# A transformer layer on eight cores: the weight sums of a seven-product scheme move to VectorE

### Which function is being tuned?

```python
def layer(x):
    x = x + layernorm(attn(layernorm(x)))          # causal attention, Wq Wk Wv Wo with biases
    x = x + layernorm(ffn(layernorm(x)))
    return x

def ffn(x):
    gate = x @ (w_gate / 127).T
    up = x @ (w_up / 127).T
    return (silu(gate) * up) @ (w_down / 127).T
```

### What was edited?

1. The weight sums go from GpSimd to VectorE. A new order of the blocks in memory (a11, a22, a12, a21, in place of a11, a12, a21, a22) lets two of them be one instruction: three instructions for sums and two for differences per chunk, so three semaphore counts (`NSUM`) in place of five.
2. ScalarE copies a step's second bank before the silu of the step before, not after it.
3. The last three chunks, not two, go half by half. With it the loads of `s_wd` groups 1 and 2 come one step earlier, and the reload of x1 waits for group 2 of these.
4. Loads are spread: of the plain chunks' weights one is issued earlier (at `scale` 22), and two stand under other events; raw weights of chunks 4 and 5 are loaded seven and six gu steps earlier, into other buffers, and the first eight `s_wd` loads take other places and times.

```diff
-ST_ORDER = ([(hc, pr) for hc in range(4, NHC - 2) for pr in range(2)]
-            + [(hc, pr) for pr in range(2) for hc in range(NHC - 2, NHC)])
+ST_ORDER = ([(hc, pr) for hc in range(4, NHC - 3) for pr in range(2)]
+            + [(hc, pr) for pr in range(2) for hc in range(NHC - 3, NHC)])
...
-NSUM = 5
+NSUM = 3
+SUM_AT = {ST_FIRST[_hc - 2] + 1: _hc for _hc in range(7, NHC)}
+DIFF_AT = {ST_FIRST[_hc - 1]: _hc for _hc in range(7, NHC)}
...
-    s_wr = [sbuf("s_wr0", 2048, BF16, "wv"), sbuf("s_wr1", 2048, BF16, "wv", 4096),
+    s_wr = [sbuf("s_wr0", 2048, BF16, "xs"), sbuf("s_wr1", 2048, BF16, "xs", 4096),
...
-        [("xs", 2048 * k) for k in range(8)]
+        [("xs", 8192 + 2048 * k) for k in range(4)] + [("wv", 2048 * k) for k in range(4)]
... ScalarE, in a step
                 act.copy(s_m3[e][:], bank(b0)).then_inc(m_mc, 1)
+                act.wait_ge(m_sp, 7 * n_ + 2)
+                act.copy(s_m4[e][:], bank(b0 + 1)).then_inc(m_mc, 1)
                 if n_ >= 1:
                     silu11(n_ - 1)
-                act.wait_ge(m_sp, 7 * n_ + 2)
-                act.copy(s_m4[e][:], bank(b0 + 1)).then_inc(m_mc, 1)
... VectorE
+        def w_sums(hc):
+            k = (hc - 4) % 3
+            v.wait_ge(m_gs[k], 16 * ((hc - 4) // 3 + 1))
+            v.tensor_tensor(s_wn[k][:, 0:1024], s_wr[k][:, 0:1024], s_wr[k][:, 1024:2048],
+                            ALU.add).then_inc(m_ws, 1)
+            v.tensor_tensor(s_wn[k][:, 1024:1536], s_wr[k][:, 0:512], s_wr[k][:, 512:1024],
+                            ALU.add).then_inc(m_ws, 1)
+        def w_differences(hc):
+            k = (hc - 4) % 3
+            v.wait_ge(m_ws, NSUM * (hc - 4) + 2)
+            v.tensor_tensor(s_wr[k][:, 1024:1536], s_wr[k][:, 1024:1536], s_wr[k][:, 512:1024], ALU.subtract)
+            v.tensor_tensor(s_wr[k][:, 1536:2048], s_wr[k][:, 1536:2048], s_wr[k][:, 0:512],
+                            ALU.subtract).then_inc(m_ws, 1)
... VectorE, in gu
+                if k == 11:
+                    w_sums(4)
+                    w_differences(4)
+                if k == 15:
+                    w_sums(5)
+                    w_differences(5)
... VectorE, in a step
                 if n_ == 0:
+                    w_sums(6)
+                    w_differences(6)
...
                 v.tensor_tensor(h_at(hc, lo + 512, 512), s_stg[:, 512 * e:512 * (e + 1)], s_m1[e][:],
                                 ALU.mult).then_inc(m_hs, 1)
+                if n_ in SUM_AT:
+                    w_sums(SUM_AT[n_])
+                if n_ in DIFF_AT:
+                    w_differences(DIFF_AT[n_])
                 v.wait_ge(m_s11, n_ + 1)
... GpSimd (its w_sums and their calls are gone)
+            elif ev == ("scale", 22):
+                g.wait_ge(m_ve, 2 * NJ)
+                gu_load(2)
+            elif ev == ("scale", 28):
+                gu_load(3)
+            elif ev == ("scale", 29):
+                g.wait_ge(m_sc, PER_PAIR * (ND - 1))
+                gu_load(0)
             elif ev == ("scale", 27):
...
                 for j in range(8):
                     x_again(j)
-                g.wait_ge(m_ve, 2 * NJ)
-                gu_load(2)
-                gu_load(3)
-                g.wait_ge(m_sc, PER_PAIR * (ND - 1))
-                gu_load(0)
...
-                if 3 <= k < 7:
-                    wd_load()
+                    raw_load(4)
+                if k == 4:
+                    raw_load(5)
+                if k in (5, 6, 7, 8):
                     wd_load()
                 if k == 10:
                     g.wait_ge(m_op, 2 * NJ)
-                    raw_load(4)
-                    raw_load(5)
                     raw_load(6)
+                    wd_load()
+                    wd_load()
+                if k == 11:
+                    wd_load()
+                    wd_load()
... SyncE, before x1 is read again
+        sp.wait_ge(m_wd[2], 16 * WD_GROUPS[2])
         sp.wait_ge(m_sp, 7 * NST)
... host
+    wg, wu = by_hidden(L0_ffn_w_gate), by_hidden(L0_ffn_w_up)
+    wgu = np.ascontiguousarray(np.concatenate([wg[:, :, :512], wu[:, :, 512:], wg[:, :, 512:], wu[:, :, :512]],
+                                              axis=2))
```

More of the change, by code:

```diff
@@ L458, in x_blk, with gp_at @@
         return s_xt[:, o:o + 2048]
+    def gp_at(hc, which, kc):
+        o = (0, 1024)[kc // 4] if which == "gate" else (1536, 512)[kc // 4]
+        return s_gp[hc][:, o + 128 * (kc % 4):o + 128 * (kc % 4 + 1)]
     def w_blk(hc, name):
         k = (hc - 4) % 3
-        if name in ("w1", "w2", "w5"):
-            o = 512 * ("w1", "w2", "w5").index(name)
+        if name in ("w5", "w2", "w1"):
+            o = 512 * ("w5", "w2", "w1").index(name)
             return s_wn[k][:, o:o + 512]
-        o = 512 * ("a11", "w7", "w6", "a22").index(name)
+        o = 512 * ("a11", "a22", "w7", "w6").index(name)
         return s_wr[k][:, o:o + 512]
@@ L712, in pe_prog @@
                 for kc in range(ND):
-                    m = pe.matmul(bank(bg), s_gp[hc][:, 128 * kc:128 * (kc + 1)],
+                    m = pe.matmul(bank(bg), gp_at(hc, "gate", kc),
                                   xt(si, kc, 0, 512), start=(kc == 0), stop=(kc == ND - 1))
@@ L718, in pe_prog @@
                 for kc in range(ND):
-                    m = pe.matmul(bank(bg + 1), s_gp[hc][:, 1024 + 128 * kc:1024 + 128 * (kc + 1)],
+                    m = pe.matmul(bank(bg + 1), gp_at(hc, "up", kc),
                                   xt(si, kc, 0, 512), start=(kc == 0), stop=(kc == ND - 1))
@@ L1171, in raw_load @@
             g.dma_start(s_wr[k][:], dWgu[hc]).then_inc(m_gs[k], 16)
[L1173 to L1188, removed]
         def wd_load():
@@ L1301, in pool_prog @@
                     raw_load(hc + 2)
[L1302 to L1305, removed]
                 if n_ == PAIR_LAST[0] + 1:
@@ L1427, in by_hidden @@
         return np.asarray(w, np.int32).reshape(NHC, 128, ND, 128).transpose(0, 3, 2, 1).reshape(NHC, 128, 1024)
-    wgu = np.ascontiguousarray(np.concatenate([by_hidden(L0_ffn_w_gate), by_hidden(L0_ffn_w_up)], axis=2))
+    wg, wu = by_hidden(L0_ffn_w_gate), by_hidden(L0_ffn_w_up)
+    wgu = np.ascontiguousarray(np.concatenate([wg[:, :, :512], wu[:, :, 512:], wg[:, :, 512:], wu[:, :, :512]],
+                                              axis=2))
     wd = np.ascontiguousarray(np.asarray(L0_ffn_w_down, np.int32).T.reshape(NHC, 128, D))
```

### What does the profiler show before the change?

The page is one execution under the profiler, slowest core; times in us unless marked ns, Lnnn a source line. Parts: engine busy times, 40 slices in busy tenths (PEclk is TensorE's granted clock), DMA queues, the critical chain, the costliest instruction groups (busy, mean ns, idle before and its releaser), DMA issues.

```text
span 1065.6 us, 16760 instructions; the slowest of 8 cores (1053.5 to 1065.6 us)
## 1 busy us (share of the span) xinstructions
PE 962.6 (90%) x4792; PEld 403.9 (38%) x4792; DVE 507.0 (48%) x883; ACT 547.6 (51%) x706; POOL 433.8 (41%) x581
## 2 busy tenths in 40 slices
PE   3898999999989989769899889999999986999996
PEld 1443333333333333223344434444444432444442
DVE  2633444444443445237567456676666650322222
ACT  2656777777788887956655424444444430110111
POOL 2561111111111212204556578989999861111110
PEclk9998999999999999979899999999999999999999
DMA  8614101010231111720756402222222219233221
GB/s 221 201 27 84 41 22 41 22 42 22 41 61 41 32 32 33 197 62 11 229 170 146 100 1 40 40 46 50 45 40 41 40 27 207 74 108 119 101 98 59
DMA packets 36215, 80.29 MB, mean 75 GB/s; under 512 B 12896, under 2 KB 13024, under 8 KB 35872
## 3 DMA queue, kind: packets, MB, share of 16 engines
q0 software_dynamic: 11728, 35.66, 18.3%
q1 hardware_dynamic: 23968, 43.40, 12.4%
q10 hardware_dynamic: 432, 0.17, 0.1%
HBM read 89.43 MB, written 17.04 MB: 100 GB/s over the span
## 4 chain that ended last, share of the span: by engine, by line
PE 60%; POOL 11%; issue 10%; DMA 7%; ACT 6%; DVE 5%; ACTq 0%; DVEq 0%; POOLq 0%; SPq 0%
PE ps L756 14%; PE ps L738 12%; PE ps L654 10%; PE ps L535 8%; PE ps L634 6%; PE ps L523 4%; ACT s_p L852 4%; PE ps L691 4%; POOL s_wn L1188 4%; DMA s_wd<-wd 2%; POOL s_m L1295 2%; POOL s_m L1298 2%; DMA s_wv<-wv 2%; DMA den<-s_oab 1%; DVE s_small L929 1%
## 5 line engine op out<-in xcount | busy, mean ns | idle before, releaser
L852 ACT ACTIVATE s_p<-ps,s_small 128x1024 bf16<-128x1024 f32 (+1 forms) x320 | 296.1, 985 | 92.3 <-PE ps L634 90.3
L756 PE MATMUL ps<-s_wd,s_h 128*128 128x512 bf16 x768 | 168.9, 383 | 8.8 <-DMA s_wd<-wd 8.8
L654 PE MATMUL ps<-s_p,s_v 128*128 128x512 bf16 (+3 forms) x640 | 149.8, 357 | 11.0 <-DVE s_oab L1029 8.8
L535 PE MATMUL ps<-s_xt,s_wqk 128*128 128x512 bf16 x512 | 129.9, 383 | 0.0
L634 PE MATMUL ps<-s_q,s_k 64*128 64x512 bf16 (+3 forms) x640 | 97.4, 356 | 21.9 <-ACT s_p L852 20.5
L1137 POOL TENSOR_SCALAR s_small<-s_small 128x1 f32<-128x1 f32 x48 | 23.2, 483 | 227.5 <-DVE s_small L932 224.8
L756 PEld LDWEIGHTS ps<-s_wd,s_h 128*128 128x128 bf16 x768 | 75.6, 99 | 101.9 <-issue 13.3
L1155 POOL TENSOR_TENSOR s_q<-s_q 128x512 bf16<-128x512 bf16 x32 | 33.8, 1057 | 179.2 <-DVE s_q L1006 178.5
L917 ACT ACTIVATE s_xy<-s_xy,s_small 128x1024 f32<-128x1024 f32 x16 | 18.4, 1148 | 161.0 <-POOL s_small L1142 161.0
L738 PE MATMUL ps<-s_xt,s_wn 128*128 128x512 bf16 x320 | 80.9, 381 | 7.8 <-ACT s_m L904 6.3
L654 PEld LDWEIGHTS ps<-s_p,s_v 128*128 128x128 bf16 x640 | 51.6, 98 | 92.3 <-issue 62.3
(11 more groups left out here) (103 smaller groups left out, 1330.0 us busy)
## 6 DMA issues: line engine op xcount, KB each, us to landing
s_wr<-wgu POOLq DMA_DIRECT2D x20, 512.0 KB, 6.1
s_r<-inv SPq DMA_DIRECT2D x64, 128.0 KB, 2.8
s_xy<-x SPq DMA_DIRECT2D x16, 512.0 KB, 4.2
y<-s_xy SPq DMA_DIRECT2D x16, 512.0 KB, 2.9
s_x<-x SPq DMA_DIRECT2D x12, 512.0 KB, 10.3
s_wd<-wd POOLq DMA_DIRECT2D x24, 256.0 KB, 10.1
s_wqk<-wqk POOLq DMA_DIRECT2D x8, 512.0 KB, 6.5
s_xb<-x POOLq DMA_DIRECT2D x8, 512.0 KB, 6.4
```

The source lines that it names most:

```text
L535: m = pe.matmul(bank(b), wqk_at(c, w)[:, 128 * kc:128 * (kc + 1)], xt(si, kc, 0, 512), start=(kc == 0), stop=(kc == ND - 1))
L654: m = pe.matmul(bank(4 + i)[:, off:512], v_at(kt, c)[:, 64 * i:64 * i + 128], p_at(u)[:, 512 * i:512 * i + w], start=(u in GROUP_BEGIN), s ...
L756: m = pe.matmul(bank(2 * (j % 4) + h), h_at(hc, 128 * j, 128), s_wdt[hc][:, 512 * h:512 * (h + 1)], start=(hc == 0), stop=(hc == NHC - 1), ...
L852: act.activation(dst, src, AF.Exp, bias=nB[:, c:c + 1], scale=QSCALE).then_inc(m_ex, 1)
```

### How long did it take before?

| what | before |
|---|---|
| time, median of 3 | 1064.86 us |
| the profiled execution: its own time, its span | 1067.12 us, 1065.6 us (core 1, the slowest) |
| TensorE matmul busy | 962.6 us (90%), 4792 instructions |
| VectorE, ScalarE, GpSimd busy | 507.0, 547.6, 433.8 us |
| granted TensorE clock, mean of die 0 and die 1 | 0.974, 0.980 |
| load of raw weights, issue to landing | 6.1 us, 512 KB each as bf16, x20 |

### What was expected?

The prediction took TensorE to bound the kernel where the change acts, its few waits carrying the sum: -8.5 - 5 - 3 - 3 + 3 = -16.5 us, so 1048 us, range 1040 to 1058.

### Did it help?

Run time went down by 1.7%.

The changed kernel takes 1046.36 us (median of 4 runs, 1044.66 to 1048.6) against 1064.93 us; the ratio is 0.9827 with a 95% interval of 0.9803 to 0.9852, about 18.4 us less. The profiled execution took 1045.05 us, with a span of 1043.5 us on its slowest core (core 2).

The account below looks back on a forecast made before the run.

Parts of the forecast that it names:

- the wait for the down weights: Start of the down projection: TensorE's 8.8 us wait goes, as loads start earlier and the x1 reload stays away: -8.5 us.
- the second copy: In the steps: most of 6.3 us behind ScalarE's second copy goes, by new order and relieved GpSimd: -5 us.
- the start of the steps: 2.3 us of 20 idle while GpSimd is full; VectorE makes these sums earlier: -3 us with the clock.
- the end of attention: Loads delay small denominator stores, TensorE waits 7.3 us; one moved load really leaves the burst: -3 us.
- the half switch: Where chunks go half by half: a 3.5 us GpSimd wait becomes two VectorE waits of about 3 and 4: +3 us.
- The way to the other side: VectorE's slow additions make TensorE wait about 1.5 us in each of 20 chunks: about 1078 us; chance of slower 0.06.

### Why was the prediction right?

It forecast 1048 us (1040 to 1058), faster; measured were 1046.36 us. Its five places were the right ones, but that the total came so near is in part luck. Forecast and measured they are: the wait for the down weights -8.5 and -9.6 us, the second copy -5 and -9.4, the start of the steps -3 and -1.6, the end of attention -3 and -4.3, the half switch +3 and +4.9. The second copy, taken at half its size, made up for a start that gave less and a switch that cost more.

**The main cause.** Two small parts of the change carry nearly all of the gain: the second copy of ScalarE ahead of a silu (alone, on the kernel before, ratio 0.9900, 10.7 us), and the x1 reload kept off the DMA engines while the down weights are still loading (alone, ratio 0.9930, 7.5 us). Added up they are 18.2 us beside the measured 18.4; each figure has an interval of about 2.5 us either way, and no run holds just these two. The other parts nearly cancel: 4.3 us won ahead of the steps, 4.9 us lost at the half switch. The part that gives the change its name, the weight sums on VectorE, gave the steps nothing: with the copy first they take 249.5 us with the sums on GpSimd, and 249.3 us with them on VectorE and the last two chunks by halves as before.

**The wait for the down weights, forecast at 8.5 us: right.** The first to the last down matmul went from 175.1 to 165.5 us (median of the cores). On the slowest core the 8.8 us of waits had a follower that the forecast left out: 3 us at the lower clock, which fell to 0.50 after TensorE had stood still for 8.0 us. Of the two reasons given, the earlier loads and the reload held back, either is nearly enough: 167.6 us with the reload held back alone, 166.2 with the earlier loads and the reload not held back. The Trainium skill ("DMA: Bandwidth & Descriptors", section "Queues, rings and completion order") says that each DMA engine goes round the queues that have work, a packet at a time. The traces agree as far as they go: a 256 KB weight load landed in 17.5 us with the reload beside it and in 12.1 us without; how the packets took turns they do not show.

**The second copy, forecast at 5 us: right in kind, half the size.** It gave 11 us, with the sums on either engine (260.5 to 249.5 us, and 265.4 to 254.2), 1.6 of them at the start of the steps. The forecast took the row of waits, 6.3 us, as the whole cost. That row leaves out short gaps: eight matmuls with one inside took 2.04 us in place of 1.89. Step by step the kernel before lost 8.0 us in the steps 3 to 34 alone (201.5 us for 193.5 us of matmuls). The forecast also put the lateness of the silu down to a full GpSimd. That holds only for a small part: put back ahead of the copy, the silu waited 44.5 us in all with GpSimd relieved, against 51.3 us with it full, and the steps 3 to 34 still took 199.1 us. The cause is a ring: the silu needs VectorE's last sum of its step, this stands behind GpSimd's two additions, these need the step's own second copy, and the next second copy stood behind the silu. One turn took 6.2 to 6.4 us, where the matmuls of a step take 6.05. The Trainium skill ("PSUM — Partial Sum Buffer", section "Engine vs sequencer instructions") calls ScalarE's queue strictly first in, first out; the trace agrees, since a copy whose bank was full stood behind the waiting silu.

**The start of the steps, forecast at 3 us: the cause was right, the cure was not.** A full GpSimd did make a wait there: its first addition for the steps began only behind weight sums, at 624.7 us, though ScalarE's copies were done at 619.6 us. VectorE's first sum waited 4.75 us for it, and TensorE 1.5 us behind the first copy. But VectorE does not make these sums early enough either. Those of chunk 6 stand right ahead of its own first sum, which began 9.6 us after the start of the steps, against 9.1 us before, and a wait of 1.4 us stays. In the timelines before, then after (start us, length, idle before):

```profile
622.50 2.27 POOL L1188 TENSOR_TENSOR s_wr<-s_wr 128x512 bf16<-128x512 bf16 x2
624.72 1.26 POOL L1295 TENSOR_TENSOR s_m<-s_m,s_m 128x512 f32<-128x512 f32 x1
626.09 0.69 DVE L1103 TENSOR_TENSOR s_m<-s_m,ps 128x512 f32<-128x512 f32 x1 [4.75 <-POOL s_m L1295]
```

```profile
622.23 0.42 DVE L989 TENSOR_TENSOR s_wr<-s_wr 128x512 bf16<-128x512 bf16 x1
623.27 0.69 DVE L1135 TENSOR_TENSOR s_m<-s_m,ps 128x512 f32<-128x512 f32 x1 [0.61 <-PE ps L745]
```

The first two steps together fell from 16.3 to 14.7 us by the copy order: with it alone and the sums on GpSimd they take 14.7 us too, and with the silu first and the sums on VectorE 16.6 us.

**The end of attention, forecast at 3 us: about right.** The steps began 4.3 us earlier (614.1 to 609.8, medians). With the loads put together again they began at 615.5 us, and the longest wait there went from 2.1 to 5.2 us back to 6.3 to 8.3. In the timed ratio no more than 1.3 us of it can be seen, inside the interval.

**The half switch, where the last chunks begin to go half by half, forecast as a loss of 3 us with waits of about 3 and 4 us: right in kind, more in size.** The waits were 3.1 and 4.1 us in place of one of 3.5, and the loss was 4.9 us: with two chunks by halves in place of three the steps take 249.3 us, against 254.2. That is the added wait, a second one that is 1 us longer, and more time at the lower clock behind it. In TensorE's timeline after (start us, length, idle before), each chunk's first product waits for the differences, and the second wait leaves its eight matmuls at half the clock, 3.57 us for what otherwise takes 1.89 (behind the one wait of 3.1 us with two chunks by halves they took 2.76):

```profile
831.11 1.89 PE L745 MATMUL ps<-s_xc,s_wr 128*128 128x512 bf16 x8 [3.14 <-DVE s_wr L989]
...
841.36 3.57 PE L745 MATMUL ps<-s_xc,s_wr 128*128 128x512 bf16 x8 [4.05 <-DVE s_wr L989]
```

**The way to the other side, VectorE too slow for its new work: did not come.** The sums and differences took 2.5 us per chunk where 2 were forecast. TensorE's rows of waits name them only at the switch, and in the steps 3 to 34 it loses nothing (193.4 us); only at the start of the steps do they hold it up in part, as said above.

### What carries over to other kernels?

On an engine that works in order, look at what stands ahead of an urgent instruction. If that needs a result which hangs on the urgent instruction of the round before, the two close a ring, and the ring's length becomes the round's. Moving the urgent one forward opened it here and cost nothing; relieving one engine of the ring gave 2.4 of 8 us. A row of waits on TensorE's matmuls is a lower bound: set the length of a round, first matmul to first matmul, against its matmuls alone. Work taken off a full engine helps only where it does not land right ahead of an urgent instruction of the other engine, as it did at the start of the steps and at the half switch. Before loads are made earlier, see which other transfer shares the DMA engines with them and could come later: one wait on a queue did here what a new order of the steps did too, without the second wait at the half switch that the new order brought.

### What was not expected of the hardware?

VectorE's 128x512 bf16 sum took 412 ns at best and 1497 ns at worst, and the 128x1024 one 684 to 1747 ns. On the slowest core nine of the 20 took over 1.49 us, and each of them had begun 50 to 350 ns after an addition of GpSimd: one ran from 703.74 to 705.23 us, GpSimd's from 703.60 to 704.95. The other eleven took at most 0.42 us; none had such an addition more than 21 ns ahead of it, and the six additions of GpSimd that began within 40 ns of one of them took 1.51 to 1.57 us themselves, where 1.27 us is usual. The Trainium skill ("SBUF — State Buffer", section "SBUF: two separate sides") says that a VectorE operation with two inputs in SBUF and a GpSimd operation that reads SBUF hold a shared pair of ports in turn: the one that starts first has it for its whole length. The trace agrees. The product of two SBUF inputs that fell from 971 to 712 ns on average when GpSimd had less to do fits it as well: after the change 39 of the 40 took at most 0.69 us.
